# Wide attention: softmax sums of a batch gathered in 16 rows, inverted once and spread by DMA

## The diff under test

The sums product now uses a selector: the pair's two sums go to row p and to row 32 + p of the bank, accumulated over the eight pairs, so that after a batch 16 rows of the bank hold its sums. VectorE inverts rows 0 to 39 in four pieces, once a batch, during the next batch. SyncE then copies each of the 16 rows to 64 partitions by a DMA (128 KB each). ScalarE takes each pair's products out of PSUM as they are, and VectorE multiplies them by the spread inverses, all eight pairs in pairs 1 and 2 of the next batch. The output product and the norms behind it move back by four to six sub-steps.

```diff
-        self.inverse = sb("inverse", [P, SEQ])
+        self.inverse = sb("inverse", [QUAD + PAIRS, SEQ])
+        self.inverse_wide, self.raw_out = sb("inverse_wide", [P, PAIRS, SEQ]), sb("raw_out", [P, PAIRS, SEQ])
         self.y, self.y_norm = sb("y", [P, TILES, D]), sb("y_norm", [P, TILES, D])
+        self.sums_cleared, self.raw_ready = sig("sums_cleared"), sig("raw_ready", PAIRS)
+        self.spread, self.normalised = [sig(f"spread{p}", 32) for p in range(PAIRS)], sig("normalised", PAIRS)
...
-        self.inverted, self.out_t_ready = sig("inverted", PAIRS * TILES), sig("out_t_ready", PAIRS)
-
-    NORMS = {(1, 5): "y_norm1", (2, 2): "y_scale", (2, 4): "y_norm2", (3, 0): "y_add", (3, 2): "norm", (3, 5): "xn"}
+        self.inverted = sig("inverted", TILES)
+
+    NORMS = {(2, 5): "y_norm1", (3, 0): "y_scale", (3, 2): "norm", (3, 3): "y_norm2", (3, 5): "xn", (4, 0): "y_add"}
+    INVERT = {(0, 3): 0, (0, 4): 1, (0, 5): 2, (1, 0): 3}
+    NORMALISE = {(1, 2): 0, (1, 3): 1, (1, 4): 2, (1, 5): 3, (2, 0): 4, (2, 1): 5, (2, 2): 6, (2, 3): 7}
...
-        if (p, sub) == (1, 5):
+        if (p, sub) == (2, 4):
...
+            def spread(t):
+
+                sp.wait_ge(s.inverted.sem, s.inverted.at(t, TILES))
+                for p in range(PAIRS):
+                    for a in range(2):
+                        row = s.inverse[QUAD * a + p:QUAD * a + p + 1, :]
+                        sp.dma_start(s.inverse_wide[halves[a], p, :], row.unsqueeze(1).to_broadcast([1, HD64, SEQ])).then_inc(
+                            s.spread[p].sem, 16)
+
             def turn(t, kind):
                 stage = s.stage(kind, t)
                 for pair in range(PAIRS):
                     for sub in range(s.SUBS):
+                        if (pair, sub) == (1, 0) and kind != "first":
+                            spread(t - 1)
                         for name, ahead, p in s.beside(pair, sub, kind):
                             step(stage, name, t + ahead, p)
 
-            one_by_one(sp, before, turn, lambda: None)
+            one_by_one(sp, before, turn, lambda: spread(BATCH - 1))
...
+            nc.vector.memset(PS[0:QUAD + PAIRS, SUMS, :], 1.0).then_inc(s.sums_cleared.sem, 1)
...
-            def invert(t, p, c):
-
-                first = isinstance(t, int) and t * PAIRS + p == 0
+            def invert(t, c):
+
                 if c == 0:
-                    dve.wait_ge(s.sums_done.sem, s.sums_done.at(t, p + 1))
-                    if not first:
-                        dve.wait_ge(s.out_t_ready.sem, s.out_t_ready.at(t, p))
-                nc.vector.reciprocal(s.inverse[:, c * P:(c + 1) * P], PS[:, SUMS, c * P:(c + 1) * P]).then_inc(
-                    s.inverted.sem, 1)
-
-            def keep_products(t, p):
-
-                dve.wait_ge(s.inverted.sem, s.inverted.at(t, TILES * (p + 1)))
-                nc.vector.tensor_tensor(out_t[:, p, :], PS[:, OUT + p % 2, :], s.inverse[:, :], ALU.mult).then_inc(
-                    s.out_t_ready.sem, 1)
+                    dve.wait_ge(s.sums_done.sem, s.sums_done.at(t, PAIRS))
+                nc.vector.reciprocal(s.inverse[:, c * P:(c + 1) * P],
+                                     PS[0:QUAD + PAIRS, SUMS, c * P:(c + 1) * P]).then_inc(s.inverted.sem, 1)
+
+            def normalise(t, p):
+
+                dve.wait_ge(s.raw_ready.sem, s.raw_ready.at(t, p + 1))
+                dve.wait_ge(s.spread[p].sem, s.spread[p].at(t, 32))
+                nc.vector.tensor_tensor(out_t[:, p, :], s.raw_out[:, p, :], s.inverse_wide[:, p, :],
+                                        ALU.mult).then_inc(s.normalised.sem, 1)
 
             def finish_pair(pair, sub, t, kind):
 
-                back, c = {3: (1, 0), 4: (1, 1), 5: (1, 2), 0: (2, 3), 1: (2, TILES)}.get(sub, (0, 0))
-                if back and (pair >= back or kind != "first"):
-                    t_of, p = (t, pair - back) if pair >= back else (t - 1, pair - back + PAIRS)
-                    if c < TILES:
-                        invert(t_of, p, c)
-                    else:
-                        keep_products(t_of, p)
+                if kind != "first" and (pair, sub) in s.INVERT:
+                    invert(t - 1, s.INVERT[pair, sub])
+                if kind != "first" and (pair, sub) in s.NORMALISE:
+                    normalise(t - 1, s.NORMALISE[pair, sub])
...
-                invert(BATCH - 1, PAIRS - 2, TILES - 1)
-                keep_products(BATCH - 1, PAIRS - 2)
                 for c in range(TILES):
-                    invert(BATCH - 1, PAIRS - 1, c)
-                keep_products(BATCH - 1, PAIRS - 1)
+                    invert(BATCH - 1, c)
+                for p in range(PAIRS):
+                    normalise(BATCH - 1, p)
...
+            def keep_products(t, p):
+
+                act.wait_ge(s.pv_done.sem, s.pv_done.at(t, nu * (p + 1)))
+                if not (isinstance(t, int) and t == 0):
+                    act.wait_ge(s.normalised.sem, s.normalised.at(t, 0 if p >= PAIRS - 2 else p + 1 - PAIRS))
+                nc.scalar.activation(s.raw_out[:, p, :], PS[:, OUT + p % 2, :], ACT.Copy).then_inc(s.raw_ready.sem, 1)
...
+                        if sub == 1 and pair >= 2:
+                            keep_products(t, pair - 2)
+                        elif sub == 1 and kind != "first":
+                            keep_products(t - 1, pair - 2 + PAIRS)
...
+            def after():
+                keep_products(BATCH - 1, PAIRS - 2)
+                keep_products(BATCH - 1, PAIRS - 1)
+
+            one_by_one(act, before, turn, after)
...
-                    pe.wait_ge(s.out_t_ready.sem, s.out_t_ready.at(t, p - 1))
+                    pe.wait_ge(s.raw_ready.sem, s.raw_ready.at(t, p - 1))
...
             def sum_rows(t, p):
 
                 pe.wait_ge(s.added.sem, s.added.at(t, 4 * (p + 1)))
-                if not (isinstance(t, int) and t == 0 and p == 0):
-                    pe.wait_ge(s.inverted.sem, s.inverted.at(t, TILES * p))
+                if p == 0 and not (isinstance(t, int) and t == 0):
+                    pe.wait_ge(s.inverted.sem, s.inverted.at(t, 0))
                 for a in range(2):
-                    last = nc.tensor.matmul(PS[HD64 * a:HD64 * (a + 1), SUMS, :], core.ones[:, 0:HD64],
-                                            s.sums[:, p % 2, a, :], start=True, stop=True)
+                    last = nc.tensor.matmul(PS[QUAD * a:QUAD * a + PAIRS, SUMS, :], core.selector[:, p, :],
+                                            s.sums[:, p % 2, a, :], start=p == 0, stop=p == PAIRS - 1)
                 last.then_inc(s.sums_done.sem, 1)
...
-                    pe.wait_ge(s.out_t_ready.sem, s.out_t_ready.at(t, PAIRS))
+                    pe.wait_ge(s.normalised.sem, s.normalised.at(t, PAIRS))
...
+        nc.gpsimd.affine_select(out=self.selector[:, :, :], in_=self.selector[:, :, :], compare_op=ALU.not_equal,
+                                fill=1.0, base=0, pattern=[[1, PAIRS], [-1, PAIRS]],
+                                channel_multiplier=0).then_inc(self.constants_ready.sem, 1)
...
```

More of the change, by code:

```diff
@@ L1480, in turn @@
                             step(stage, name, t + ahead, p)
-            one_by_one(act, before, turn, lambda: None)
+            def after():
+                keep_products(BATCH - 1, PAIRS - 2)
+                keep_products(BATCH - 1, PAIRS - 1)
+            one_by_one(act, before, turn, after)
         @block.tensor
@@ L1487, in _ @@
             pe.wait_ge(core.weights_c.sem, core.weights_c.per_turn)
+            pe.wait_ge(s.sums_cleared.sem, 1)
             def row_scores(t, n, first):
@@ L1620, in __init__ @@
         self.mask = self.sbuf("mask", [P, P], BF16)
+        self.selector = self.sbuf("selector", [P, PAIRS, PAIRS])
         self.minus_half = self.sbuf("minus_half", [P, TILES])
         self.constants_made = self.semaphore("constants_made")
-        self.constants_ready = self.semaphore("constants_ready", 4)
+        self.constants_ready = self.semaphore("constants_ready", 5)
         self.x_first = self.semaphore("x_first")
@@ L1710, in make_constants @@
         nc.gpsimd.memset(self.ident_b[:, :], 0.0)
+        nc.gpsimd.memset(self.selector[:, :, :], 0.0)
         nc.gpsimd.memset(self.mask[:, :], 0.0).then_inc(self.constants_made.sem, 1)
```

## The computation

```python
def _L1_attn_ref(x, Wq, Wk, Wv, Wo, gamma, beta):
    q = jnp.einsum('bsd,hde->bhse', x, Wq)
    k = jnp.einsum('bsd,hde->bhse', x, Wk)
    v = jnp.einsum('bsd,hde->bhse', x, Wv)
    scores = jnp.einsum('bhse,bhte->bhst', q, k)
    scores = jnp.where(causal, scores / jnp.sqrt(E), -jnp.inf)
    attn = jax.nn.softmax(scores, axis=-1)
    out = jnp.einsum('bhst,bhte->bhse', attn, v)
    heads = out.transpose(0, 2, 1, 3).reshape(B, S, H * E)
    y = x + heads @ Wo
    ...                       # layer norm with gamma and beta
x = x + _layernorm(_L1_attn_ref(_layernorm(x), ...))
```

## Baseline

| | |
|---|---|
| median of 3 runs | 2472.7 us (2472.14 to 2484.29) |
| profiled execution, span | 2469.2 us |
| first and last wide reciprocal | 759.6 and 1615.6 us |
| 1300 to 1400 us, busy: TensorE, VectorE, ScalarE, GpSimd | 88.45, 78.78, 38.64, 51.25 us |
| granted TensorE clock, 1300 to 1400 us | 1.00 |
| 128x512 copy from PSUM by ScalarE (wide_part_high) | 597 ns |
| product times inverse out of PSUM, 128x512, VectorE | 681 ns, 64 times |

### One profiled run, no edit

The page is one execution under the profiler, slowest core; times in us unless marked ns, Lnnn a source line. Parts: engine busy times, 40 slices in busy tenths (PEclk is TensorE's granted clock), DMA queues, the critical chain, the costliest instruction groups (busy, mean ns, idle before and its releaser), DMA issues. The chain is left out here.

```text
span 2469.2 us, 42438 instructions
## 1 busy us (share of the span) xinstructions
PE 2012.4 (81%) x12552; PEld 1019.1 (41%) x12714; DVE 1722.5 (70%) x3996; ACT 1061.2 (43%) x1981; POOL 640.8 (26%) x1122
## 2 busy tenths in 40 slices
PE   3687888867648988888888989847998989979996
PEld 1344444435524444444444445322233333327774
DVE  4477767747636776877778776847888888844666
ACT  0454545533314433334333433303666666644342
POOL 1122222211124544544444545520000000000000
PEclk9899989978859999999999999966999999989998
DMA  2400000000012222222222212100000000000000
GB/s 51 107 11 11 10 11 10 10 1 0 0 39 65 65 53 53 63 52 61 55 58 51 60 50 65 40 0 10 12 8 10 9 9 9 9 1 5 8 8 13
DMA packets 91639, 72.01 MB, mean 29 GB/s; under 512 B 22113, under 2 KB 89313, under 8 KB 91489
## 3 DMA queue, kind: packets, MB, share of 16 engines
q1 hardware_dynamic: 91488, 70.25, 11.7%
HBM read 8.60 MB, written 2.10 MB: 4 GB/s over the span
## 5 line engine op out<-in xcount | busy, mean ns | idle before, releaser
L482 ACT ACTIVATE last_probs<-banks 128x512 f32<-128x512 f32 x512 | 282.3, 594 | 161.9 <-PE banks L638 127.4
L361 DVE TENSOR_REDUCE last_neg_max<-banks 128x2 f32<-128x1024 f32 x256 | 309.4, 1221 | 56.9 <-PE banks L548 52.8
L1477 ACT ACTIVATE wide_probs<-banks 128x512 f32<-128x512 f32 (+1 forms) x384 | 200.9, 524 | 338.3 <-PE banks L1577 334.7
L1326 DVE TENSOR_REDUCE wide_neg_max<-banks 128x1 f32<-128x128 f32 (+3 forms) x512 | 229.7, 470 | 82.0 <-PE banks L1499 70.3
L482 ACT ACTIVATE first_probs<-banks 128x512 f32<-128x512 f32 (+1 forms) x384 | 190.4, 523 | 194.1 <-PE banks L638 188.3
L361 DVE TENSOR_REDUCE first_neg_max<-banks 128x2 f32<-128x256 f32 (+3 forms) x256 | 204.2, 821 | 85.6 <-PE banks L552 84.0
L1341 DVE RECIPROCAL wide_inverse<-banks 128x128 f32<-128x128 f32 x256 | 241.3, 946 | 8.8 <-PE banks L1522 8.6
L1577 PE MATMUL banks<-wide_q,wide_k 128*128 128x512 bf16 (+2 forms) x1016 | 205.4, 305 | 9.3 <-DMA wide_q<-wide_max_t 6.8
L1511 PE MATMUL banks<-wide_probs,wide_v 128*64 128x512 f32 (+3 forms) x1024 | 183.9, 460 | 3.2 <-POOL wide_probs L1301 3.2
L638 PE MATMUL banks<-last_q_alone,last_qkt 128*128 128x512 bf16 x483 | 167.7, 389 | 23.0 <-ACT last_probs L482 8.7
L548 PE MATMUL banks<-last_qkt,last_q_alone 128*128 128x512 bf16 x490 | 156.5, 399 | 26.0 <-DVE last_neg_max L361 15.1
(11 more groups left out here) (266 smaller groups left out, 3727.9 us busy)
## 6 DMA issues: line engine op xcount, KB each, us to landing
wide_q<-wide_part_high SPq DMA_DIRECT2D x128, 128.0 KB, 2.4
wide_k<-wide_part_high SPq DMA_DIRECT2D x256, 64.0 KB, 2.0
wide_q<-wide_part_low SPq DMA_DIRECT2D x128, 64.0 KB, 2.0
wide_k<-wide_part_low SPq DMA_DIRECT2D x128, 64.0 KB, 2.0
first_q_alone<-first_qkt SPq DMA_DIRECT2D x32, 128.0 KB, 2.6
last_q_alone<-last_qkt SPq DMA_DIRECT2D x32, 128.0 KB, 2.5
first_q_alone<-first_max_t SPq DMA_DIRECT2D x128, 2.0 KB
wide_q<-wide_max_t SPq DMA_DIRECT2D x128, 2.0 KB
```

Source lines behind the costliest of these rows:

```text
L361: nc.vector.tensor_reduce(s.neg_max[:, g, c, 2 * half:2 * half + 2], PS[:, bank:bank + 2, 0:keys], AX.X, ALU.max, negate=True).then_inc(s. ...
L482: nc.scalar.activation(s.probs[:, n % KEPT * GH + j, 0:width], PS[:, ST + j % 2, 0:width], ACT.Exp, scale=scale).then_inc(s.exp_done.sem, 1)
L1326: nc.vector.tensor_reduce(s.neg_max[:, p, c, a:a + 1], PS[:, n % 2, 0:P * (c + 1)], AX.X, ALU.max, negate=True).then_inc(s.row_max.sem, 1)
L1477: nc.scalar.activation(s.probs[:, sub, 0:width], PS[:, ST + i % 2, 0:width], ACT.Exp, scale=scale).then_inc(s.exp_done.sem, 1)
```

## Timing with the edit

The kernel now needs 23.6% more time.

The changed kernel takes 3065.7 us (median of 4 runs, 3057.8 to 3070.8) against 2478.5 us before (median of 4, 2472.1 to 2484.8): a ratio of 1.236, 95% interval 1.232 to 1.240. It is 587 us slower; the range of the prediction ended at 2600 us.

A forecast was written before the change was run, and what follows sets the result against it. TensorE, about 88% busy in program order in the wide stage, was taken to be held up by waits for VectorE. Stalls 78 plus tail 13 minus gain 20 made 71 us slower: 2544 us, range 2495 to 2600 us.

The forecast's parts named there:

- the pace of the spreads: SyncE's queue, 16 spreading DMAs a batch: issued 0.66 us apart like a pair's twelve DMAs, 10.6 us in all.
- a slower pace from one row: Spreads on SyncE's queue, each reading one partition: if slower than the placements, the stall grows toward 2600 us.
- slack: Row maxima at pair 2: leaving 11.5 us later and landing 2.4 us after issue, they have about 0.2 us to spare.
- a standstill of 11 us a batch: TensorE at pair 2 waits about 11 us for the delayed maxima, in seven batches, 78 us.
- 78 + 13 = 91 us: Spread costs: 78 us of TensorE stalls in seven batches, 13 us exposed after the last batch (10.6 + 2.4).
- the prediction's own sum: Whole kernel: 78 + 13 - 20 = 71 us slower, 2544 us.
- The gain, 20 us net in the forecast: VectorE's relief gives back about 40 us of TensorE's waits; ScalarE's evictions cost 20 us; net 20 us gained.
- not 40: TensorE's waits for VectorE: nearly all of 22.8 us and a quarter of 74.6 us given back, about 40 us.
- priced at 20 us: ScalarE, 64 evictions of about 0.6 us before the exp of sub-step 1: at most 38 us, counted as 20.
- The strongest way to the other side: SyncE's queue delay is taken up; VectorE's 40 us remain against a 13 us tail: 2446 us; faster 0.09.

## Review

### Why the prediction had the right direction and a wrong size

**The main cause.** After the change the kernel takes 3065.7 us, 587 us more, because each of the 16 DMAs a batch that spread an inverse over 64 rows reads all of its 131072 bytes from one row, which goes at 27.5 GB/s, and they stand on SyncE's queue ahead of transfers that TensorE waits for. When each of them read 64 rows instead, with the same bytes, destinations and order, the kernel took 2556.9 us; without them it took 2462.9 us.

**The step that failed.** The term that was mis-sized is the pace of the spreads. The prediction read the spacing of the placements (the DMAs that bring parts of Q and K to their places), 0.66 us, from the timeline of before and gave it to the spreads: "The new order issues 16 x 0.66 = 10.6 us of spreads". The placements read 64 rows each (those of 128 KB read each row twice), and their rows of the trace say nothing of a DMA that reads one row 64 times. The spreads left 4.77 us apart once the first three were out, 16 of them in 64.4 us, and landed after 18.2 us. With bf16 inverses, half the bytes from one row, they left 2.36 us apart. The prediction did name a slower pace from one row as a risk, but only "toward 2600 us", without a price.

**Where a page of the Trainium skill bears.** SBUF — State Buffer, in the section "Door 1: The DMA port swizzle", says that DMA bandwidth depends on how many of 16 ports the partitions reach, that four neighbouring partitions share a port and that 32 further on is the same port; it gives a port's rate as 32 bytes a cycle at 850 MHz, which is 27.2 GB/s. The trace agrees in size with its 27.5 and 27.8 GB/s, 1 and 2% above it. An estimate from the page alone is 131072 B / 27.2 GB/s = 4.8 us a spread. The runs don't tell a limit of one row from a limit of one port: no run read several rows of one port.

**The rest of the sum held.** The mechanism was that SyncE issues in program order, that the row maxima which TensorE needs at the start of pair 2 stand behind the spreads, and that there is next to no slack there (0.2 us). It gave a standstill of 11 us a batch at a spacing of 0.66 us, and 78 + 13 = 91 us for all the spreads. With the spreads reading 64 rows, thus issued 0.63 us apart, TensorE waited 11.15 us at that place, and the kernel took 2556.9 us, 94 more than without spreads; the forecast was 2544. The slack was read loosely, since it gave the 2 KB of the maxima the landing time of a 128 KB placement, 2.4 us, where 1.76 us after the last issue TensorE was at work; that is too little to matter.

The step from the fast to the slow spreads follows the same mechanism. In a batch the last maxima leave 17.5 us after the first spread starts where each reads 64 rows (1102.65 to 1120.11) and 80.9 us after it where each reads one (1042.19 to 1123.07), 63.4 us later. Seven such delays, and at the end of the stage a wait of 80.6 instead of 16.2 us for the last batch's products, make 508 us; the two times differ by 509. Put into the prediction's own sum, 16 x 4.77 = 76.3 us in the place of 10.6 us, in seven batches and at the tail, gives 2544 + 8 x 65.7 = 3070 us. So the single mis-sized term is nearly the whole miss; that this sum comes within 4 us of 3065.7 is in part luck, as the gain in it was 10 us too high.

**How the 603 us over the kernel without spreads show in the waits.** TensorE's waits for the placed maxima rose from 13.5 to 412.0 us, its waits before the row scores, for VectorE's search of the maxima, from 17.3 to 126.1 us, and the wait at the end for the last batch's normalised products from 8.3 to 80.6 us; the wait for the low bf16 part of Q and K fell by 7.5 us. Sum: 572 us. TensorE's busy time rose as well, from 2010.6 to 2043.2 us for the same 12714 products; these 33 us about close the sum, and the lower clock in the standstills (last section) is a likely but unproven reason. The second of the waits was not foreseen, and it takes its share of each batch's delay, which is why TensorE stands still for 57 us and not for 77 at pair 2: VectorE works in program order too, and the multiplications that wait for a spread (303.4 us idle before them) stand ahead of row maxima that TensorE needs.

**The gain, 20 us net in the forecast, was 10 us.** Without the spreads the change takes 2462.9 against 2473.3 us. The kernel without spreads has 165 us less busy time on VectorE (1558.0 against 1722.5), and gave back 13.6 us of TensorE's waits, not 40: the low part's wait fell from 74.6 to 66.5 us and the row maxima's from 22.8 to 17.3. With 32 of 256 reciprocals left, most of what stayed can't have been behind one. Against this the evictions of the products by ScalarE, priced at 20 us for standing ahead of an exponential, cost nothing that shows by that place: with each moved behind the exponential, the kernel took 2464.1 against 2462.9 us. One error took 26 us from the gain and the other gave back up to 20; that the net came within 10 us is luck. The two waits that grew without being foreseen, for the placed maxima (6.8 to 13.5 us) and for the last batch's products (4.3 to 8.3 us), are in the measured net too.

**The strongest way to the other side** was that the queue would take the delay up, as SyncE issues faster than TensorE needs. It didn't, even with the spreads that read 64 rows: they cost 94 us over none.

### What to carry to other kernels

A DMA's price goes with the rows that it reads as well as with its bytes: a broadcast from one SBUF row ran here at 27.5 GB/s, and a line of them left one every 4.77 us where copies of equal size from 64 rows left every 0.63. Price such a DMA by a measured one of its own kind, or measure one first. Before transfers are put on a queue that also carries short, late, urgent ones, add up what stands ahead of the urgent one and compare it with the slack at the place where it is awaited. Busy time taken off an engine is worth only what the busiest engine's waits for it can give back: here 165 us less of work were worth 13.6 us of waits.

### What the runs showed of the hardware

- A DMA issue is not a fixed cost of the issuing queue. With the same kind of instruction on SyncE's queue the issue took 0.60 us (median) where the DMA read 64 rows and 4.77 us where it read one. With 18.2 us to landing and one issue every 4.77 us, about four (18.2 / 4.77 = 3.8, an estimate) were under way at once; in each batch the first three were issued in 0.5, 0.6 and 1.5 us and the fourth in 4.8. Reading a row more than once is not slow in itself: the 128 KB placements read each of 64 rows twice and landed in 2.4 us.
- The slow transfers hold back others behind them on the same queue: the first two placements after the spreads read 64 rows and still took 4.70 and 4.77 us to issue and the third 1.48, the later ones about 0.6.
- TensorE's clock fell in the standstill. The stretch of the kernel after, 80 us from the start of a batch's spreads until the maxima are due, by busy times of each engine, granted clock, DMA share and GB/s:

```profile
1042.00:1122.00 80.00, 10.04 (x58) 4.12 (x56) 6.97 (x15) 3.57 (x7) 6.05 (x11) 0.57 0.84 34
```

  The clock was 1.00 in the first 11 us of it, in which TensorE was busy for 6.7 us, and 0.50, the lower of the two levels (1.2 of 2.4 GHz), from 1060 to 1120 us, in which it was busy for 2.6 of 60 us. It was still 0.50 from 1120 to 1128 us, when the work had begun again at 1124.83, and 1.00 from 1130 to 1200 us. The 1024 products of probabilities and V were busy for 186.4 us in this kernel and 180.2 us without the spreads, 6 us more: a small part of the loss.
- A high share of busy DMA engines is no sign of much data. In the same 80 us they were busy for 0.84 of the time and moved 34 GB/s, where before the change a share of 0.20 went with 50 GB/s over the wide stage (760 to 1720 us). A mean of 0.84 over the 16 engines is 13 engines' worth of busy time, so the slow reads were not left to a few of them.
